# Raw input to the DFT, another order of the spherical stage, and a tail that reads experts by register

## The edit

- The DFT takes the raw input; the mean over channels is taken out by the columns of the DFT matrix, and the reciprocal deviation is multiplied in where DVE reads the DFT's result. The loads come in another order, with four mode blocks behind the convolution weights.
- Two of the four masked copies of the inverse Legendre table move from ACT to DVE. Memsets of POOL are cut into pieces. Search for the weights' largest values, and the splitting of the weights, are placed later and in halves.
- The sum over tokens for the router is formed by PE, for the last group from centred values times the reciprocal deviation. The choice is taken from the softmax's argument and the pair's weights by a Tanh. PE reads the expert number into a register and addresses the split weights by it, in place of copies.
- W2 and its bias are centred over the output channels beforehand, so the sum needs no mean of its own. The down products follow their Gelu one by one, and for groups 2 and 3 PE adds the residual by a product with the identity.

```diff
-        dft[s, s] = fwd.reshape(2 * NM, C).T
+        waves = fwd.reshape(2 * NM, C).T
+        dft[s, s] = waves - waves.mean(0)
...
-            nc.vector.tensor_copy(XF[:, :, 8 * k:8 * k + 8].rearrange("p x c -> p c x"),
-                                  PC[:, (2 + k % 2) * CH:(3 + k % 2) * CH].rearrange("p (c x) -> p c x", c=8)).then_inc(xf_ok, 1)
+            nc.vector.tensor_tensor(XF[:, :, 8 * k:8 * k + 8].rearrange("p x c -> p c x"),
+                                    PC[:, (2 + k % 2) * CH:(3 + k % 2) * CH].rearrange("p (c x) -> p c x", c=8),
+                                    rstd[i].unsqueeze(2).to_broadcast([P, PAIR, 2 * NM]), ALU.mult).then_inc(ln_xh, 1)
...
-            step(v.tensor_scalar(row(3), PC[0:B, 0:E1], float(H * W), None, ALU.mult))
-            step(v.reciprocal(row(11), row(3)))
-            step(v.tensor_scalar(row(11), row(11), CAP, 1.0, ALU.mult, ALU.min))
+            step(v.reciprocal(row(11), RT[0:B, 16:24]))
+            step(v.tensor_scalar(row(11), row(11), CAP / (H * W), 1.0, ALU.mult, ALU.min))
             step(v.tensor_tensor(row(3), row(2), row(11), ALU.mult))
             softmax_in(row(3), 3)
+            step(v.max(row(11), row(3)))
+            v.max_index(ridx[:, :], row(11), row(3)).then_inc(choice_ok, 1)
+            dve.wait_ge(choice_ok, 1)
+            first = []
+
+            def first_bias(b):
+                first.append(dve.value_load(ridx[b:b + 1, 0:1], min_val=0, max_val=E1 - 1))
+                v.tensor_copy(f1bx[:, b, 0:1], f1b[:, bass.ds(first[b], 1)]).then_inc(f1b_ok0, 1)
+
+            first_bias(0)
             dve.wait_ge(rt_exp, 4)
             step(softmax_out(row(5), row(6), 3))
-            step(v.max(row(11), row(6)))
-            step(v.max_index(ridx[:, :], row(11), row(6)))
-            softmax_in(row(11, 2), 6)
-            dve.wait_ge(rt_exp, 6)
-            step(softmax_out(row(8, 2), row(12, 2), 6))
+            step(v.max(row(12), row(6)))
...
+            v.tensor_copy(wdT[:, :], RT[0:E1, P:2 * P]).then_inc(rt_ok, 1)
+            v.tensor_copy(tws[:, 0:2 * B], RT[:, 24:24 + 2 * B]).then_inc(rt_ok, 1)
+            dve.wait_ge(rt_ok, 5)
             for b in range(B):
-                e = dve.value_load(ridx[b:b + 1, 0:1], min_val=0, max_val=E1 - 1)
-                v.tensor_copy(f1x[:, b, 0, :, :], f1s[:, :, bass.ds(e * HID, HID)])
-                v.tensor_copy(f1bx[:, b, 0:1], f1b[:, bass.ds(e, 1)])
-                v.tensor_scalar(f2x[:, b, 0, :], f2[:, bass.ds(e, 1), :].rearrange("p a c -> p (a c)"),
+                v.tensor_scalar(f2x[:, b, 0, :], f2[:, bass.ds(first[b], 1), :].rearrange("p a c -> p (a c)"),
                                 tws[:, 2 * b:2 * b + 1], None, ALU.mult).then_inc(sel_ok0, 1)
             dve.wait_ge(rt_ps, 6)
-            step(v.tensor_copy(bia[:, :], PC[:, 0:C]))
-            v.tensor_tensor(xh3, xh3, bia[:, :].unsqueeze(1).to_broadcast([P, NT, C]), ALU.add).then_inc(rt_ok, 1)
-            dve.wait_ge(rt_ok, 5)
+            v.tensor_copy(bia[:, :], RT[:, 2 * P:2 * P + C]).then_inc(rt_ok, 1)
+            dve.wait_ge(rt_ok, 6)
+            for k in (2, 3, 0, 1):
+                tokens = xh3[:, k * PAIR:(k + 1) * PAIR, :]
+                v.tensor_tensor(tokens, tokens, bia[:, :].unsqueeze(1).to_broadcast([P, PAIR, C]), ALU.add).then_inc(bias_ok, 1)
 
         def gates_here(eng, it):
...
+            load_input(0)
+            sp.dma_start(eye[:, :], t["eye"]).then_inc(eye_in, 16)
+            load_input(1)
+            sp.dma_start(dft[:, :], t["dft"]).then_inc(dft_in, 16)
+            load_input(2)
+            load_input(3)
             sp.dma_start(quad[:, :], t["quad"]).then_inc(leg_in, 16)
             sp.dma_start(pfw, t["pct_fwd"]).then_inc(leg_in, 16)
+            sp.dma_start(tab[:, :], t["table"]).then_inc(tab_in, 16)
+            sp.dma_start(piv, t["pct_inv"]).then_inc(piv_in, 16)
+
             def modes(lp):
                 sp.dma_start(Wm[lp][:, :], t["modes"][lp]).then_inc(wm_in[lp], 16)
 
             for lp in range(4):
-                modes(lp)
-            sp.dma_start(piv, t["pct_inv"]).then_inc(piv_in, 16)
-            for lp in range(4, LP):
                 modes(lp)
             sp.wait_ge(xf_ps, 4)
             sp.dma_start(cvr, t["conv_w"]).then_inc(conv_in, 16)
             sp.dma_start(cvm, t["conv_m"]).then_inc(conv_in, 16)
+            for lp in range(4, LP):
+                modes(lp)
             for dst, name in ((idft, "idft"), (spread, "spread"), (eye4, "eye4"), (gb, "gate_b"), (f1b, "f1_b"),
                               (f2b, "f2_b"), (wr, "route_w"), (br, "route_b"), (gam, "gamma"), (bet, "beta")):
                 sp.dma_start(dst[:, :], t[name]).then_inc(small_in, 16)
...
             def turn_input(k):
-                pe.wait_ge(ln_xh, k + 1)
+                pe.wait_ge(x_in[k], 16)
                 if k >= 2:
                     pe.wait_ge(xt_ok, k - 1)
                 for j in range(4):
                     last = nc.tensor.transpose(PC[:, (k % 2) * CH + j * P:(k % 2) * CH + (j + 1) * P],
-                                               xc[2 + k][:, 2 * j:2 * j + 2, :].rearrange("p a c -> p (a c)"), eye[:, :])
+                                               res[:, 8 * k + 2 * j:8 * k + 2 * j + 2, :].rearrange("p a c -> p (a c)"),
+                                               eye[:, :])
                 last.then_inc(xt_ps, 1)
...
-                if k == 3:
-                    pe.wait_ge(amaxr_ok, 1)
...
             turn_back(0)
             legendre_back(2)
-            turn_peaks(0)
             turn_back(1)
-            spread_peaks(0)
             legendre_back(3)
             turn_back(2)
+            turn_peaks(0)
             turn_back(3)
-            turn_peaks(1)
-            spread_peaks(1)
+            spread_peaks(0)
...
+            def token_sum(k):
+
+                for j in range(PAIR):
+                    last = mm(RT[0:C, 0:B], xh3[:, k * PAIR + j, :], tab[:, C_MEAN:C_MEAN + B],
+                              start=(k == 0 and j == 0), stop=False)
+                return last
+
+            pe.wait_ge(t_ok, 2 * NP_ * E0)
+            token_sum(0)
             keep_clock(KEEP["L1"])
             turn("L1")
-            keep_clock(KEEP["X3"])
+            token_sum(1)
             turn(f"X{NP_ - 1}")
             keep_clock(KEEP["conv"])
             conv_last()
-
-            turn("L2")
-            pe.wait_ge(ysb_ok, NP_)
-            pe.wait_ge(msum_ok, 4)
-            for k in range(4):
-                last = mm(PC[0:C, 0:B], msum[:, k, :], tab[:, C_MEAN:C_MEAN + B], start=(k == 0), stop=(k == 3))
+            keep_clock(KEEP["L2"])
+
+            pe.wait_ge(ln_xh, ln_use["L2"] + 1)
+            token_sum(2)
+            pe.wait_ge(rmean_ok, 1)
+            for j in range(PAIR):
+                last = mm(RT[0:C, 0:B], xc[ln_set["L3"]][:, j, :], rmean[:, j, :], start=False, stop=(j == PAIR - 1))
             last.then_inc(rt_ps, 1)
             pe.wait_ge(rt_ok, 1)
-            mm(PC[0:B, CH:CH + E1], meanT[:, :], wr[:, :], start=True, stop=True).then_inc(rt_ps, 1)
+            mm(RT[0:B, 8:16], meanT[:, :], wr[:, :], start=True, stop=True).then_inc(rt_ps, 1)
+            turn("L2")
             pe.wait_ge(rt_ok, 2)
-            mm(PC[0:B, 0:E1], ones[0:B, 0:B], rt[:, 2, :], start=True, stop=True).then_inc(rt_ps, 1)
-            turn("L3")
+            mm(RT[0:B, 16:24], ones[0:B, 0:B], rt[:, 2, :], start=True, stop=True).then_inc(rt_ps, 1)
+            pe.wait_ge(xL_lo, 1)
+            pe.wait_ge(m1_free, m1_use[f"Y{NP_ - 1}"] + 1)
+            for j in range(PAIR):
+                last = nc.tensor.transpose(ML[:, j * P:(j + 1) * P], xsL[:, j].rearrange("p a c -> p (a c)"), eye16[:, :])
+            last.then_inc(xL_ps, 1)
             keep_clock(KEEP["choice"])
-            pe.wait_ge(rt_ok, 3)
-            mm(PC[:, CH:CH + 2 * B], ones[0:B, :], rt[:, 10, :], start=True, stop=True).then_inc(rt_ps, 1)
-            mm(PC[0:E1, 0:P], rt[:, 9, :], spread[:, :], start=True, stop=True).then_inc(rt_ps, 1)
-            keep_clock(KEEP["gates"])
-            pe.wait_ge(rt_ok, 4)
-            mm(PC[:, 0:C], wdT[:, :], f2b[:, :], start=True, stop=True).then_inc(rt_ps, 1)
-            keep_clock(KEEP["bias"])
-            pe.wait_ge(m0_free, m0_use["L3"] + 1)
+            pe.wait_ge(choice_ok, 1)
+            pe.wait_ge(m0_free, m0_use["L1"] + 1)
+            chosen = {}
 
             def ffn_hidden(n):
                 half, b, k = n // 8, n % 8 // 2, n % 2
                 if half == 0:
-                    pe.wait_ge((sel_ok0, sel_ok1)[k], b + 1)
+                    chosen[b, k] = pe.value_load(ridx[b:b + 1, k:k + 1], min_val=0, max_val=E1 - 1)
                 if n >= 4:
                     pe.wait_ge(fh_ok, n - 3)
                 bank = PA[:, (n % 4) * CH:(n % 4 + 1) * CH]
                 xv = XT3[:, half * 16:half * 16 + 16, b * W:(b + 1) * W]
-                mm(bank, f1x[:, b, k, 0, :], xv, start=True, stop=False)
```

(293 more changed lines are left out.)

139 lines of the change are left out of this document (71 added, 68 removed).

## The computation

```
x = x + spherical(_ln_c(x))     # rfft over 32 longitudes, Legendre sums, 32x32 complex
                                # weights per mode, back; x is 4 x 32 x 32 x 64
t = t + experts0(_ln_t(t))      # 16 experts of 64 -> 128 -> 64, gate chosen by top 2 per token
x = x + conv3x3(_ln_c(x))       # sign weights
h = _ln_t(t)                    # the last layer works on h
logits = mean(h, axis=1) @ Wr + br            # per image
r = softmax(logits); loads = r.sum(0) * S
r = softmax(r * where(loads > cap, cap / loads, 1))
top_w, top_i = top_k(r, 2); top_w = softmax(top_w)      # two experts for a whole image
out = sum_e w_e * (gelu(h @ W1[e] + b1[e]) @ W2[e] + b2[e])
t = t + layer_norm(out + h) * gamma + beta    # over 64 channels
```

## Where the time went without the edit

| | |
|---|---|
| time, median of 3 | 361.67 us (357.21 to 362.42) |
| time of the profiled execution | 360.19 us |
| its span | 357.6 us |
| PE busy | 290.5 us (81%) |
| DVE busy | 265.6 us (74%) |
| POOL busy | 219.9 us (61%) |
| ACT busy | 193.4 us (54%) |
| DMA moved | 50.10 MB, mean 140 GB/s |

### Profiler output for the unedited kernel

How to read it: one execution, slowest core, us unless ns; L and a number is a source line. 1 busy time by engine, 2 the same in 40 slices (tenths; PEclk the granted TensorE clock), 3 DMA queues, 4 the chain that set the end, 5 groups by cost and what they waited for, 6 DMA issues and landing times.

```text
span 357.6 us, 7164 instructions
## 1 busy us (share of the span) xinstructions
PE 290.5 (81%) x2694; PEld 148.7 (42%) x2694; DVE 265.6 (74%) x499; ACT 193.4 (54%) x285; POOL 219.9 (61%) x191
## 2 busy tenths in 40 slices
PE   2873687759899798998998998998999987368940
PEld 2863576734233232332442332542323556354540
DVE  5758536789879968889657889549998465966496
ACT  3759928446466355655635654635464636336941
POOL 8940661100997599785968785964979930073073
PEclk9996889869999999999999999999999999857996
DMA  6999430003973475540664430864331000000002
GB/s 174 427 422 369 171 135 27 1 0 110 379 282 121 132 286 203 187 132 12 227 268 159 172 122 3 270 249 136 119 117 59 2 3 0 2 0 1 4 33 88
DMA packets 14841, 50.10 MB, mean 140 GB/s; under 512 B 2644, under 2 KB 3544, under 8 KB 13400
## 3 DMA queue, kind: packets, MB, share of 16 engines
q1 hardware_dynamic: 14808, 49.66, 38.6%
HBM read 48.34 MB, written 1.31 MB: 139 GB/s over the span
## 4 chain that ended last, share of the span: by engine, by line
PE 43%; DVE 15%; ACT 4%; issue 3%; DVEq 0%; POOL 0%; ACTq 0%; POOLq 0%
PE PC L684 12%; PE PA L670 6%; PE PA L671 5%; PE PA L674 4%; PE PA L675 3%; PE PC L636 3%; DVE Wm L1366 2%; PE PC L674 2%; PE PC L675 1%; DVE stats L1175 1%; PE PC L797 1%; ACT Wm L988 1%; DVE Wm L1176 1%; PE PA L788 1%; DVE stats L1182 1%
## 5 line engine op out<-in xcount | busy, mean ns | idle before, releaser
L1104 POOL TENSOR_TENSOR regL<-Wm 128x512 f32<-128x512 f32 x114 | 149.9, 1347 | 55.2 <-DVE Wm L1366 34.5
L988 ACT ACTIVATE Wm<-PA,inv 128x512 f32<-128x512 f32 x128 | 87.2, 688 | 85.9 <-PE PA L671 85.6
L1366 DVE SCALAR_TENSOR_TENSOR Wm<-PA,inv,Wm 128x512 f32<-128x512 f32 x86 | 63.1, 744 | 27.1 <-ACT Wm L988 23.9
L684 PE MATMUL PC<-regL,w 128*64 128x512 f32 x256 | 68.6, 616 | 2.8 <-ACT regL L942 1.9
L670 PE MATMUL PA<-regL,w1s 128*128 128x512 f16 x128 | 49.6, 388 | 0.5 <-ACT Wm L988 0.5
L671 PE MATMUL PA<-regL,w1s 128*128 128x512 f16 x128 | 49.0, 383 | 0.0
L1366 DVE SCALAR_TENSOR_TENSOR Wm<-PC,inv,Wm 128x512 f32<-128x512 f32 x42 | 31.2, 744 | 11.8 <-ACT Wm L988 10.9
L674 PE MATMUL PA<-regL,w2s 128*128 128x512 f16 x86 | 33.1, 385 | 3.2 <-DVE Wm L1366 3.2
L670 PEld LDWEIGHTS PA<-regL,w1s 128*128 128x128 f16 x128 | 12.7, 99 | 55.2 <-ACT Wm L988 44.3
L675 PE MATMUL PA<-regL,w2s 128*128 128x512 f16 x86 | 33.0, 384 | 0.0
L684 PEld LDWEIGHTS PC<-regL,w 128*64 128x64 f32 x256 | 12.9, 134 | 30.0 <-issue 23.8
(11 more groups left out here) (226 smaller groups left out, 533.2 us busy)
## 6 DMA issues: line engine op xcount, KB each, us to landing
Wm<-gate_rows SPq DMA_DIRECT2D x63, 512.0 KB, 4.2
Wm<-in_modes SPq DMA_DIRECT2D x8, 1024.0 KB, 15.6
Wm<-in_w SPq DMA_DIRECT2D x2, 1024.0 KB, 6.1
res<-in_x SPq DMA_DIRECT2D x4, 256.0 KB, 4.0
w2s<-in_pct_inv SPq DMA_DIRECT2D x1, 1024.0 KB, 15.6
out<-res SPq DMA_DIRECT2D x4, 256.0 KB, 2.5
w1s<-in_pct_fwd SPq DMA_DIRECT2D x1, 512.0 KB, 6.0
w<-in_w SPq DMA_DIRECT2D x1, 512.0 KB
```

What stands on the lines that cost most here:

```text
L684: last = mm(yp[C * half:C * half + C, :], w3[:, e, :], hid[(2 * it + half) % HSL], start=(e == 0), stop=(e == E0 - 1))
L988: acti(ssb[u % 4], h1p[u % 2], ACT.Silu, scale=inv[:, S_W1:S_W1 + 1]).then_inc(silu_ok, 1)
L1104: nc.gpsimd.tensor_tensor(hid[u % HSL], tsb[u % 4], gbc[it % RING][:, half * CH:(half + 1) * CH], ALU.mult).then_inc(hid_ok, 1)
L1366: v.scalar_tensor_tensor(out=tsb[u % 4], in0=h2p[u % 3], scalar=inv[:, S_W2:S_W2 + 1], in1=ssb[u % 4], op0=ALU.mult, op1=ALU.mult).then_in ...
```

## Forecast, written ahead of the run

Where the change acts, chains passing from engine to engine were taken to bound the kernel, with the expert loop unchanged. 361.7 - 5.5 (spherical stage) - 10 (tail) gave about 346 us, range 340 to 353.

## Timing with the edit

Change in run time: +4.1%.

The changed kernel took 374.65 us (median; 373.76 to 377.24) against 360.48 us for the kernel before (357.21 to 362.42) in the same comparison: ratio 1.0406, 95% interval 1.0365 to 1.0447. It is 4% slower. The profiled execution has a span of 375.4 us, against 357.6.

The account below looks back on a forecast made before the run.

Parts of the forecast that it names:

- 5.5 us in the spherical stage: Before the expert loop: DFT some 4 us earlier, spreading of the spectrum 5 to 6 us earlier; gain carried 5.5 us.
- 10 us in the tail: From the router's sum to the end: earlier hidden products and less DVE work, less register loads and lower clock; 10 us.
- the down products follow one by one: Tail on PE: down products follow sixteen Gelu of 0.70 us, so PE ends near 337 us.
- The start of the tail: Router's sum to first hidden product, 11.45 us before: without row sums, softmax steps and weight copies, about 7 us earlier.
- The finish: After PE's end: only groups 2 and 3 remain, without mean and sum; about 7 us of DVE instead of 15.
- only moves: DVE's work up to the expert loop, which began at 77.8 us, merely moves; so 5.5 us of gain was carried.
- its way to the other side: DVE limits before the loop, register loads stop half-clock PE; both gains eaten, about 362 us; within 2% had 0.05.

## Review

### Why the prediction was wrong

The prediction was 346 us, faster by 4%, from a gain of 5.5 us in the spherical stage and 10 us in the tail. The kernel took 374.65 us against 360.48.

**The main cause: 256 small products lost their overlap on PE.** Each down product has 32 columns of weights and writes 32 partitions of PSUM. The kernel before sent four neighbours to four different groups of 32; the change sends 16 neighbours to the same group. In the profile 64 products took 1.92 us before and only 16 took 1.90 us after, with records of the same length (219 ns). With nothing but this loop order (image outermost) put into the kernel before, it took 373.83 us, 1.0396 times its time (1.0336 to 1.0456), which is the whole measured loss (1.0406). In that kernel 64 products took 6.68 us; with two images side by side they took 3.51 us. With four groups side by side put back into the changed kernel it took 360.77 us (ratio 1.002).

The Trainium skill has a rule on this in "TensorE: Matmul & The Clock Gate", Part 3 on packing small matmuls: products whose outputs start at different multiples of 32 partitions run concurrently in the array, with 2.38 times the speed for three column tiles. The traces agree, with 3.5 times for four (6.68 against 1.92 us). "TensorEngine Tiling (Array Packing)", section Theoretical Speedup, gives up to 4 times for a dimension of 32; the runs stay a little below.

**The step that failed** is the sentence that the down products follow one by one, so that PE ends near 337 us. It put no cost on the new order: it left the products at their old 30 ns (1.92 us for 64) and looked only at when their operands are ready. They cost 119 ns (1.90 us for 16), and the last one started at 366.8 us. The diff showed the loop over images moving outwards; it was read as a change of waits only. Nor did any run reach 337 us: with four groups side by side and the last hidden products pulled forward, the last down product ended at 344.8 us.

**The start of the tail was right, and this trace hides it.** I said the first hidden product comes 7 us earlier. Counted from the router's sum it came after 5.9 us instead of 11.45, a gain of 5.6. But that sum itself came 4.2 us later (319.24 against 315.0), so 1.35 us were left. That lateness belongs mostly to this one execution. Two kernels that differ from the changed one only behind the router's sum (four groups side by side, with the last hidden products behind or ahead of the residual) had the sum at 313.10 and 314.56 us and the first hidden product at 319.50 and 320.80, 5.7 to 7 us before the 326.45 of the kernel before. In them the expert loop took 208.0 and 208.4 us from its first hidden product to its last Silu, and 207.8 in the kernel before; in the changed kernel's trace it took 210.2, with a granted clock of 0.91 from 120 to 140 us in place of 1.00. The last convolution there took 3.43 us, against 2.13 before and 2.14 and 2.13 in those two; in the changed kernel's trace the granted clock was 0.53 during it, all but the lower level of 1.2 GHz, and 1.00 around it in each of the others (300 to 310 us).

**The finish had the right size by luck.** From PE's end on I expected about 7 us of DVE, with only groups 2 and 3 left; from 366.16 us to the last instruction at 372.5 there are 6.4 us. Only two groups were left because PE came so late that groups 0 and 1 were long done. With the products at their old price and the last hidden products pulled forward, the second group's sum began at 337.22 us and DVE ended at 349.55: 12.3 us, where the kernel before took 15.2 from 339.55 on. One root on POOL takes 2.1 us of these (2.7 with the step ahead of it).

**Nothing of the 5.5 us of the spherical stage reached the loop.** Its mechanism was right at first: the DFT ended 4.0 us earlier and the spreading 4.3 us earlier. Then two things stood in its way. PE idled 6.6 us (3.4, 1.9 and 1.3) within the mode and Legendre products for reasons that the profile does not show ("issue"), where it had idled 1.6 us. And the search for the largest weights was moved behind the last combination on DVE and behind the third transposition on PE, so DVE, which had nothing to do from 45.8 to 52.9 us, was then busy nearly without a gap from 62.2 us until the last weight half at 79.1 us (16.0 of 16.9 us). With the search in its old place (and four groups side by side) the loop started at 75.84 in place of 77.64 us, although PE idled 6.9 us on "issue": the order of the search costs about 2 us by these two traces. So the stalls did not keep the loop from starting early there; what they cost in the changed kernel itself is not shown. The step that failed here is that DVE's work up to the loop "only moves": it moved onto the path to the loop, and the term of 5.5 us measured -1.3 (77.8 to 79.1 us). Two other traces of the same code had the loop start at 77.64 and 78.73 us, and three of the kernel before (two of them with its down products reordered) had 78.09, 77.55 and 76.65, so no gain beyond their spread. My prediction had named this queue as its way to the other side, but priced it together with register loads and the clock at 362 us; the register loads look small (mostly 0.27 to 0.33 us of "issue" ahead of a hidden product that reads its expert number; no run takes them out).

**What the rest of the change is worth.** With four groups side by side and the last hidden products ahead of the second block of down products, the changed kernel took 355.15 us, 0.987 times the kernel before (0.979 to 0.996). With the hidden products behind the first half of the down products and the residual it took 360.77 us, and ACT idled 9.83 us. From the router's sum to the end the better order took 37.9 us, against 42.6 in the kernel before. So the tail's gain is real, some 5 us of the 10 that were forecast, and depends on PE's order too.

What stays open: whether the stretches named "issue" are waits for instructions, which the last part makes likely and no edit tested. One of them came in all four kernels with the change at the same count of mode products (after 100 rows, before the last 28 of the first half: 1.92, 2.35, 1.71 and 2.01 us), and not in the kernel before; the others moved or were absent in one of them.

### What to carry to other kernels

With products of 32 columns, the order of the loops sets PE's price: keep the index that picks the group of output partitions innermost, and price such a product by the distance between starts in the trace, not by the length of its record. Before splitting a block "so that each piece follows its producer", compare what the early start brings with what the lost overlap costs: here the stretch from the first hidden to the last down product grew by 22 us, against a Gelu of 0.70 us. When an engine in order gets work earlier, look at what stands behind it in the queue: four late hidden products left ACT idle for 9.83 us. And before a late start is blamed on the change, look at another trace of the same code: here 6.1 us of it came and went.

### What the runs showed of the hardware beyond that

- Small DVE instructions can take many times their usual time while POOL clears memory. In the changed kernel a DVE instruction on 128x2 values ran beside a memset of POOL:

```profile
60.88 1.30 POOL L1192 MEMSET regG<- 128x136 f16 x2
60.92 1.28 DVE L344 TENSOR_SCALAR sc<-amaxr 128x2 uint32<-128x2 uint32 x1
```

The same instruction took 0.17 us before the change, with no memset beside it. The two table copies that the change gave to DVE took 6.80 us, from 17.51 to 24.31, and POOL's memsets ran beside them until 21.8. This agrees with the Trainium skill, "SBUF — State Buffer", section Who interferes with whom: copies, casts and tensor_scalar can take a port pair that DVE shares with GpSimd, and the later of the two is blocked for the whole of the other's instruction. No run here separates the copies' own time from the blocking.

- PE can stand still inside a run of small products without a wait that the profile names: 1.43 and 2.01 us within 256 rows of down products in one run, 0.88 us in the first 256 and 1.45 in the second in another, 0.40 and 2.01 us in the second 256 of the kernel before. In the kernel before with one group at a time, where PE's rows come 52 ns apart instead of 15, the down products show 0.4 us of it in all, ahead of the first weight load, and none within the run. The DMA part of the profile has a queue that it calls "instruction" (q8), which moves blocks of 0.02 MB. In the run with four groups one of them moved at 333.5 us; PE fell idle at 333.8 and went on at 335.82. The queue's line from 333.5 to 333.75 us (packets, MB, share of 16 engines):

```profile
q8 instruction: 1, 0.02, 23.0%
```

The same holds for each of the 20 stretches of "issue" within the mode, Legendre and down products in the traces of the kernel before and of the four kernels with the change: PE went on 2.3 to 2.9 us after such a block had moved. With one group at a time these blocks come 6.4 and 6.6 us apart in the long run of down products, about what 128 rows take there (6.68 us), and with two groups 128 rows take 3.51 us: in neither does PE stand still within the down products. With four they pass in 1.92 us, less than that delay. It looks as if PE had run through its instructions faster than they came. This rests on the times alone: no run changes the supply.
